# A two-layer graph network on one core: more picked rows by matrix products, and the neighbour search moved behind the first partial maximum

## The chip, the cores and the metric

The kernel runs on one core of a Trainium2 chip. The metric is the device time of one execution in microseconds (us). The time before is the median of three runs.

## What is computed

There are 8 batches of 2048 nodes with 256 features (fp32) and a 0/1 adjacency matrix (int32, about 3% ones). The reference, cut:

```python
# layer 0
h = relu(layernorm(x))
idx = first 25 neighbours of each node, in order of their number   # top_k of -index under the mask
agg = max over those rows of h (0 takes part where a node has 25 neighbours or fewer)
x = x + relu(concat([h, agg]) @ W0 + b0)
# layer 1
h = relu(layernorm(x)) @ W1
e = leaky_relu(s1[:, None] + s2[None, :], 0.4)       # s1 = h @ a1, s2 = h @ a2
att = softmax(where(adj > 0, e, -1e20), axis=1)
x = x + gelu(att @ h)
```

## The kernel before, in words

**Tiles and steps.** The nodes of a batch are 16 tiles of 128. A step (`v = 16 b + t`, t from 0 to 15) finishes tile v of layer 0 and works on layer 1 of the batch before: in steps 0 to 7 two "items" (blocks of 128 columns of the attention) are computed anew for the first 8 row tiles ("first sweep"), in steps 8 to 15 their stored halves are multiplied for the other 8. Batch 0 has no layer 1 beside it, and after the last step a tail does layer 1 of batch 7. Each engine has its own program in a fixed order, written out by hand in functions called `step`; semaphores connect them.

**Gathers.** GpSimd (POOL) does nothing but issue indirect DMAs (L498): for each tile 25 of them, each fetching one neighbour row for all 128 nodes, from a table of h in HBM into `gb[0]` (13 slots) and `gb[1]` (12 slots). Before tile g it waits for `idx_ready` g + 1, and before each of the two parts for `maxed[c]`, since a part's buffer is free once VectorE (DVE) has taken its maximum. The "first maximum" is `chunk_max(0, v + 1)`, gb<-gb at L892, the "second maximum" `chunk_max(1, v)`, hl<-gb, also L892; step v begins on DVE with the second maximum of tile v and holds, near its end, the first maximum of tile v + 1.

**Search.** The neighbour numbers come out of `search` (L833 to L880): interleaved MAX8 and MATCH_REPLACE instructions that find 25 words and, of the tile before, 25 nodes. In step v it ends with the numbers of tile v + 2 (L879). It stands ahead of the normaliser (five small operations, L812 to L821) and of the first maximum.

**Picks.** In batch 0, tiles 1 to 15 fetch only 23 rows by gathers. The last two come from TensorE (PE): `spread` (L1247) copies a neighbour number across partitions, `one_hot` (L899, DVE) compares it with all 2048 node numbers, and `pick` (L1261) multiplies the one-hot matrix with the batch's h rows in SBUF, 16 matrix products into `ps_n`; ScalarE (ACT) copies the result into `gb[1]` (L611, `copy_picks`) and the second maximum waits for that.

**A step on PE** (L1341 to L1386): transposes of h and the maximum (L1350), the product with W0 (L1354, L1355), the attention product of an item (`av`, L1285), transposes of the adjacency signs in two halves (L1235) with picks between, transposes of y (L1369), the search's words (L1270 to L1274), the product with W1 (L1378, L1380), the second attention product. ACT copies each half of the transposed signs out twice (L515, L518) before the next half or the words may be written.

**SyncE (SP)** issues all other DMAs in one fixed order: adjacency rows, x rows (`load_xn` for the next batch's normalisation, used by the statistics at L1162 in steps 6 to 13), halves of the attention items to and from HBM, and results.

Of the kernel before, what the change touches and what calls it, by code (L numbers as in the profile page):

```python
# [69 lines left out]
def graph_layers(nc, x, adj, W0, b0, W1, a1, const_f, const_i, out):  # L70
    ctx = ExitStack()
    with ctx:
# [55 lines left out]
        top2 = [sb(f"top2_{u}", [P, 32], fp32) for u in range(2)]  # L128
# [83 lines left out]
        def picks(g):  # L212

            return 2 if 1 <= g < TILES else 0
# [59 lines left out]
        def _(sp):  # L274
# [71 lines left out]
            def step(b, tb, t, n, a, l, e, w, last, new, old):  # L346
# [15 lines left out]
                if n:  # L362
                    m = (b + 1) * PAIRS + t - N_FIRST

                    sp.wait_ge(hn_stored[u], (b + 1) * 64 + (t - N_FIRST) // 2 * 16)
                    load_xn(m, xn[u][:, :, :], xn_in[u])
# [12 lines left out]
                if l and not (b == NB - 1 and t == 15):  # L379
# [8 lines left out]
                    else:  # L388
                        load_l(tb, b, t + 1, (t + 1) % 2)
                if old and not before and l:  # L390
                    store_p(it - 2, 0)
                if new and sweep:
                    load_p(it + 1, 1) if last and t == 15 else load_p(it, 0)
                if a:
                    sp.wait_ge(S["signed"], v + 5)
                    load_adj(v + 6, u)
                if l:
# [4 lines left out]
                if new and t == 8 and picks_before((b + 1) * TILES) > picks_before(b * TILES):  # L402
                    sp.wait_ge(S["leaky_ready"], b * TILES)
                    for half in range(2):
                        sp.dma_start(val[half][:, :].rearrange("p (k c) -> p k c", c=C),
                                     table[tb][half * HALF:(half + 1) * HALF, :].rearrange("(k p) c -> p k c", p=P)
                                     ).then_inc(S["rows_in"], 16)
                if n:
# [4 lines left out]
                    store_hn(1 - tb, t - N_FIRST, m, u, xn[u][:, :, :])  # L413
# [15 lines left out]
            def round_(b, tb, first=False, last=False):  # L429

                for t in range(TILES):
                    step(b, tb, t, n=0 <= t - N_FIRST < PAIRS and not last, a=not (last and t >= 10),
# [3 lines left out]
                    if not first:  # L436
# [5 lines left out]
                        if t == 9:  # L442
# [62 lines left out]
        def _(act):  # L505
# [255 lines left out]

            round_(0, first=True)
# [8 lines left out]
        def _(dve):  # L771
# [57 lines left out]
            def search(o, a, u, find_words, find_nodes):  # L829
# [23 lines left out]
                if find_nodes:  # L853
                    dve.wait_ge(order, nn)
                    nn = o.mark(V.max(top2[u][:, 0:8], nodes))
                for r in range(1, 4):
# [3 lines left out]
                    if find_nodes:  # L860
                        dve.wait_ge(order, nn)
                        nn = o.mark(V.match_replace(work, top2[u][:, 8 * r - 8:8 * r], nodes if r == 1 else work, 0.0))
# [624 lines left out]
```

## Time and profile before

| | |
|---|---|
| median of three runs | 4220.09 us (4215.88 to 4223.54) |
| profiled execution, its own time | 4237.53 us |
| span of its instructions | 4235.6 us, 46406 instructions |
| granted clock of TensorE, mean | 0.757 |
| busy share of the span | PE 67%, DVE 81%, ACT 48%, POOL 72% |
| gathers | 3166 of the main form, 4 more for the last tile |

The profile is one execution. Busy shares count instructions only: POOL's 0.3 us between two gathers counts as idle. A group of the page ends with the idle time of its engine just before its instructions and with what ended most of it. In a timeline, the first number is the start within the span and the second how long it took; "x16" is several instructions of one line merged; fp32 products have two records each, so a pick's 16 products are x32. In the second column of a merged row the end is that of the last one, and instructions of PE overlap their neighbours by 0.1 to 0.2 us.

### The profile page before, as it was taken

What the parts mean: (1) busy time and instruction counts of PE and PEld (TensorE: products, weight loads), DVE (VectorE), ACT (ScalarE), POOL (GpSimd) and SP (SyncE); (2) the same over time, 40 slices, a digit from 0 to 9 for tenths busy, and PEclk for the clock granted to TensorE, in tenths of its full rate; (3) what the DMA queues carried; (4) which work ended last, traced back from release to release, by engine and by line L of the source; (5) the groups of instructions that cost most, each with busy time, mean ns of one, the idle gap of its engine ahead of it and who ended that gap; (6) DMA issues with size and microseconds to landing.
All of it is one profiled execution on the core that took longest, in us unless ns stands there. A gap on an engine that the chain in (4) does not pass through costs nothing. (4 is left out here: it accounts for less than half of the span.)

```text
span 4235.6 us, 46406 instructions
## 1 busy us (share of the span) xinstructions
PE 2843.2 (67%) x14588; PEld 2155.5 (51%) x14588; DVE 3413.7 (81%) x7244; ACT 2018.3 (48%) x2719; POOL 3053.6 (72%) x3176
## 2 busy tenths in 40 slices
PE   4878846666666666666666666667666666666679
PEld 3666634444444454445544444445444445444458
DVE  6878789966998669986799767997689966898666
ACT  4323356533665236653366424663356632665236
POOL 5776677777777777777777777777777777777740
PEclk9988867777777777777777777767777777777779
DMA  6554566666666666666666666666666666666641
GB/s 221 162 177 151 168 192 212 215 219 221 198 214 212 222 215 205 214 226 223 203 213 205 227 220 199 213 206 223 224 210 214 215 219 209 215 221 194 188 154 49
DMA packets 411355, 856.34 MB, mean 202 GB/s; under 512 B 66851, under 2 KB 247974, under 8 KB 394726
## 3 DMA queue, kind: packets, MB, share of 16 engines
q0 software_dynamic: 152160, 415.70, 31.7%
q1 hardware_dynamic: 258950, 437.67, 30.6%
q8 instruction: 117, 1.92, 0.2%
q14 instruction: 128, 1.05, 0.1%
HBM read 710.50 MB, written 142.61 MB: 201 GB/s over the span
## 5 line engine op out<-in xcount | busy, mean ns | idle before, releaser
L498 POOL DMA_INDIRECT gb<-h_table,idx x3166 | 3048.7, 963 | 1033.6 <-issue 954.6
L1285 PE MATMUL ps_av<-hz,lk 128*128 128x256 f32 x3584 | 1070.1, 464 | 85.9 <-DVE hz L985 85.8
L892 DVE TENSOR_REDUCE hl<-gb 128x256 f32<-128x3328 f32 x127 | 734.8, 5786 | 342.6 <-DMA gb<-h_table,idx 304.0
L1285 PEld LDWEIGHTS ps_av<-hz,lk 128*128 128x128 f32 x3584 | 843.3, 242 | 306.2 <-issue 154.9
L892 DVE TENSOR_REDUCE gb<-gb 128x256 f32<-128x3328 f32 x128 | 748.4, 5847 | 4.8 <-DMA gb<-h_table,idx 4.8
L1354 PE MATMUL ps_l<-w,hcat 128*128 128x256 f32 x1016 | 455.2, 626 | 85.7 <-ACT hcat L654 85.7
L1350 PE MATMUL ps_l<-cf,hl 128*128 128x128 f32 x508 | 112.0, 361 | 573.6 <-issue 493.1
L654 ACT COPY hcat<-ps_l 128x512 f32<-128x512 f32 x127 | 74.5, 586 | 741.6 <-PE ps_l L1350 741.6
L515 ACT ACTIVATE sg<-ps_c 128x1024 bf16<-128x1024 bf16 x256 | 260.2, 1017 | 331.5 <-PE ps_c L1235 320.9
L1354 PEld LDWEIGHTS ps_l<-w,hcat 128*128 128x128 f32 x1016 | 309.5, 319 | 193.2 <-ACT hcat L654 128.5
L1350 PEld LDWEIGHTS ps_l<-cf,hl 128*128 128x128 f32 x508 | 73.0, 180 | 618.6 <-issue 618.6
L598 ACT ACTIVATE ps_n<-val,s2p 128x512 f32<-128x512 f32 x448 | 291.7, 685 | 153.8 <-DVE lk L974 153.7
L1235 PE MATMUL ps_c<-cb,sg 128*128 128x128 bf16 x2048 | 169.8, 230 | 270.6 <-ACT stage L518 240.7
L974 DVE SCALAR_TENSOR_TENSOR lk<-val,ps_n 128x512 f32<-128x512 f32 x448 | 288.5, 684 | 21.0 <-ACT ps_n L598 20.8
L1235 PEld LDWEIGHTS ps_c<-cb,sg 128*128 128x128 bf16 x2048 | 136.2, 102 | 314.5 <-issue 276.9
L948 DVE CUSTOM_DVE_ANT_0 val<-nbt,s_all 128x512 f32<-128x512 bf16 x448 | 282.9, 683 | 1.2 <-DVE s_all L1002 1.0
L1378 PE MATMUL ps_l<-w,h1t 128*128 128x257 f32 x508 | 246.9, 636 | 42.4 <-ACT h1t L679 42.4
L1170 DVE SCALAR_TENSOR_TENSOR x<-ps_l,xl 128x256 f32<-128x256 f32 x127 | 53.6, 422 | 259.4 <-PE ps_l L1355 259.1
L518 ACT ACTIVATE stage<-ps_c 128x1024 uint8<-128x1024 bf16 x256 | 260.0, 1016 | 0.0
L510 ACT ACTIVATE sg<-ad 128x2048 bf16<-128x2048 int32 x128 | 243.7, 1904 | 7.1 <-DMA ad<-in_adj 7.0
L604 ACT ACTIVATE lk<-lk,nb 128x2048 f32<-128x2048 f32 x112 | 223.6, 1997 | 5.3 <-DVE lk L974 5.3
L583 ACT ACTIVATE nbt<-edges 128x2048 bf16<-128x2048 uint8 x112 | 212.7, 1899 | 15.3 <-DVE m_p L948 15.2
(181 smaller groups left out, 4002.2 us busy)
## 6 DMA issues: line engine op xcount, KB each, us to landing
ad<-in_adj SPq DMA_DIRECT2D x128, 1024.0 KB
p_rest<-lk SPq DMA_DIRECT2D x112, 512.0 KB, 3.5
lk<-p_rest SPq DMA_DIRECT2D x112, 512.0 KB, 4.2
gb<-h_table,idx POOLq DMA_INDIRECT x3166
edges_t<-stage SPq DMA_DIRECT2D x32, 1024.0 KB
edges<-edges_t SPq DMA_DIRECT2D x64, 512.0 KB, 6.6
xl<-in_x SPq DMA_DIRECT2D x128, 128.0 KB
hl<-h_table SPq DMA_DIRECT2D x128, 128.0 KB
```

The source lines that it names most:

```text
L498: pool.indirect_dma_start(gb[c][:, s + (c > 0), :], None, table[tb], bass.IndirectOffsetOnAxis(idx[u][:, k:k + 1], 0)).then_inc(gathered[c ...
L510: nc.scalar.activation(sg[:, :], ad[u][:, :], ACT.Sign).then_inc(S["signed"], 1)
L515: nc.scalar.activation(bits[:, tiles, :], sgt.rearrange("p (m n) -> p m n", n=P), ACT.Square).then_inc(S["bits_ready"], 1)
L518: nc.scalar.activation(stage[:, tiles, col:col + P], sgt.rearrange("p (m n) -> p m n", n=P), ACT.Relu).then_inc(S["edges_ready"], 1)
L598: nc.scalar.activation(ps_n[:, k % 2 * PIECE:(k % 2 + 1) * PIECE], val[jj][:, p:p + PIECE], ACT.Relu, scale=1 - SLOPE, bias=s2p[:, bass.ds ...
L892: V.tensor_reduce(dst, gb[c][:, :, :].rearrange("p k c -> p c k"), AX.X, ALU.max).then_inc(maxed[c], 1)
L948: ins = V.tensor_tensor_reduce(out=val[jj][:, p:p + PIECE], in0=nbt[:, p:p + PIECE], in1=s1_all[:, p:p + PIECE], scale=1.0, scalar=-3e38, ...
L974: ins = V.scalar_tensor_tensor(out=q[:, p:p + PIECE], in0=val[jj][:, p:p + PIECE], scalar=SLOPE, in1=ps_n[:, k % 2 * PIECE:(k % 2 + 1) * P ...
L1235: ins = T.transpose(sgt[:, m * P:(m + 1) * P], sg[:, (half * PAIRS + m) * P:(half * PAIRS + m + 1) * P], identb)
L1285: ins = T.matmul(ps_av[:, k * C:(k + 1) * C], lk[jj][:, k * P:(k + 1) * P], hz[jj][:, :], start=False, stop=False)
L1354: T.matmul(ps_l[:, 0:C], hcat[:, k, :], w0[:, k, :], start=k == 0, stop=False)
L1378: T.matmul(ps_l[:, 0:C + 1], h1t[:, k, :], w1[:, k, :], start=k == 0, stop=k == 1)
```

## The change

It does six things.

1. `picks(g)`: tile 0 of batch 0 gets one pick (it had none), tiles 1 to 15 keep two, and in batches 1 to 7 tiles 10 to 15 get one each. POOL issues 43 gathers fewer.
2. For those later picks the h rows of the batch are loaded back from the table into `val[0]` and `val[1]` in step 8, in four loads of 512 KB put between the other DMAs of the step (the kernel before had the code for two loads of 1 MB there, never used). In batches 1 to 7 the one-hot matrix is made in `s1_all`.
3. DVE: in steps 8 to 15, and in all of batch 0, the search stands behind the first maximum. In batches 1 to 7 the one-hot of tile v + 2 is the last thing of step v, ahead of the second maximum of step v + 1. In batch 0 the one-hots of tile v + 1 follow `read_words` early in step v.
4. PE: `spread(v + 2)` follows the products with W1 in step v, ahead of the second attention product; the buffer `top2` is single now. ACT's `copy_picks` for a tile with one pick stands behind the copies of the second sign half.
5. The x rows for the statistics are loaded one step ahead (`n_next`).
6. The addition of the residual to a finished half (`flush`, 4 operations) is moved on DVE from the end of step 9 to the start of step 10, right behind the second maximum; ACT's part of it stays in step 9.

```diff
         def picks(g):
-            return 2 if 1 <= g < TILES else 0
+            if g < TILES:
+                return 2 if g else 1
+            return 1 if g % TILES >= 10 else 0
...
+            def load_rows(b, tb, q):
+                sp.wait_ge(S["leaky_ready"], b * TILES - 1 + q // 2)
+                half = HALF // 2
+                sp.dma_start(val[q // 2][:, q % 2 * half * 2:(q % 2 + 1) * half * 2].rearrange("p (k c) -> p k c", c=C),
+                             table[tb][q * half:(q + 1) * half, :].rearrange("(k p) c -> p k c", p=P)
+                             ).then_inc(S["rows_in"], 16)
...
+                if n_next:
+                    sp.wait_ge(hn_stored[1 - u], (b + 1) * 64 + (t + 1 - N_FIRST) // 2 * 16)
+                    load_xn((b + 1) * PAIRS + t + 1 - N_FIRST, xn[1 - u][:, :, :], xn_in[1 - u])
...
+            def one_hots(g):
+                for i in range(picks(g)):
+                    dve.wait_ge(S["keys_spread"], picked_before(g + 1))
+                    dve.wait_ge(S["picked"], picked_before(g))
+                    V.tensor_tensor(onehot[i].rearrange("p (m n) -> p m n", n=P),
...
+                if fl is not None and t > 8:
+                    flush(o, fl)
...
                 if words:
                     read_words(o, v + 3)
+                if v + 1 < TILES:
+                    one_hots(v + 1)
                 if l:
...
-                    if v < LAST:
-                        for k in range(picks(v + 1)):
-                            one_hot(v + 1, k)
...
-                if nodes:
+                behind = not (new and not sweep)
+                if nodes and not behind:
                     search(o, v + 3, u, words, nodes)
                 if l:
                     normaliser(o, PAIRS + v, u, slice(0 if n else 2, 3))
...
                 if g:
                     chunk_max(o, 0, v + 1)
-                if fl is not None:
+                if nodes and behind:
+                    search(o, v + 3, u, words, nodes)
+                if fl is not None and t < 8:
                     flush(o, fl)
...
+                if TILES <= v + 2 <= LAST:
+                    one_hots(v + 2)
                 if v == LAST:
                     early_leaky(1)
...
-                spread(v + 1)
                 if l:
...
                     ins.then_inc(S["h_done"], 1)
+                if v + 2 <= LAST:
+                    spread(v + 2)
                 if old:
                     av(it - 1, 1)
```

The tile that a step picks for is v + 1: with picks for tiles 10 to 15, steps 9 to 14 hold a pick on PE, and steps 8 to 13 end with a one-hot on DVE.

**On DVE, end of step 10 of batch 3.** Before, from the search's last operations to the second maximum of step 11 (L875 and L879 search, L812 to L821 normaliser, L892 the maxima, L985 scaled rows for the attention product):

```order
L875 TENSOR_TENSOR bt<-topi,ci 128x200
L879 TENSOR_SCALAR idx<-top_0 128x25
L812 TENSOR_TENSOR lt<-rs_0 128x3
L814 SCALAR_TENSOR_TENSOR lt<-mv,lt 128x3
L817 TENSOR_SCALAR lt<-lt 128x3
L819 TENSOR_TENSOR rs<-rs_0,lt 128x3
L821 SCALAR_TENSOR_TENSOR nmr<-mv,rs 128x3
L892 TENSOR_REDUCE gb<-gb 128x256
L985 TENSOR_SCALAR hz<-h_all,rz 128x256
```

Now, the same end of the step (L894 is the search's last operation, L915 the one-hot, L907 the second maximum of step 11):

```order
L889 TENSOR_SCALAR hi<-topi 128x25
L890 TENSOR_TENSOR bt<-topi,ci 128x200
L894 TENSOR_SCALAR idx<-top 128x25
L1002 TENSOR_SCALAR hz<-h_all,rz 128x256
L915 TENSOR_TENSOR s_all<-ps_n,place 128x2048
L907 TENSOR_REDUCE hl<-gb 128x256
```

The normaliser and the first maximum are no longer there: they stand ahead of the search's twenty operations. The one-hot stands between the search and the next second maximum.

**On PE, step 10 of batch 3.** Before:

```order
L1285 MATMUL ps_av<-hz,lk 128x256 x8
L1235 MATMUL ps_c<-cb,sg 128x128 x16
L1369 MATMUL ps_l<-cf,y 128x128 x2
L1270 MATMUL ps_c<-cb,sg 128x16 x16
L1272 MATMUL ps_c<-cb 128x256
L1274 MATMUL ps_c<-cb,sg 128x16 x16
L1378 MATMUL ps_l<-w,h1t 128x257 x2
L1380 MATMUL ps_l<-h1t,wa 128x128 x2
L1285 MATMUL ps_av<-hz,lk 128x256 x8
```

Now:

```order
L1308 MATMUL ps_av<-hz,lk 128x256 x8
L1258 MATMUL ps_c<-cb,sg 128x128 x8
L1284 MATMUL ps_n<-val,s_all 128x256 x16
L1258 MATMUL ps_c<-cb,sg 128x128 x8
L1391 MATMUL ps_l<-cf,y 128x128 x2
L1293 MATMUL ps_c<-cb,sg 128x16 x16
L1295 MATMUL ps_c<-cb 128x256
L1297 MATMUL ps_c<-cb,sg 128x16 x16
L1400 MATMUL ps_l<-w,h1t 128x257 x2
L1402 MATMUL ps_l<-h1t,wa 128x128 x2
L1270 MATMUL ps_n<-cf,top 128x128
L1308 MATMUL ps_av<-hz,lk 128x256 x8
```

A pick (L1284) stands between the two halves of the sign transposes, and the spread of the number of tile v + 2 (L1270) behind the product with W1.

## Rows read from the trace of the kernel before

**Rows 1.** The page: busy times, queue 1, and the costliest group

```profile
PE 2843.2 (67%) x14588; PEld 2155.5 (51%) x14588; DVE 3413.7 (81%) x7244; ACT 2018.3 (48%) x2719; POOL 3053.6 (72%) x3176
...
q1 hardware_dynamic: 258950, 437.67, 30.6%
...
L498 POOL DMA_INDIRECT gb<-h_table,idx x3166 | 3048.7, 963 | 1033.6 <-issue 954.6
```

**Rows 2.** Waits (engine line waited for: us in total, times, longest us)

```profile
DVE bn L1162 <- DMA xn<-in_x: 77.2, 29, 6.9
```

**Rows 3.** Timeline, batch 4, steps 11/12 (start us, us, engine line op, count [idle])

```profile
2463.58 0.95 POOL L498 DMA_INDIRECT gb<-h_table,idx  x1 [0.30 <-issue]
...
2466.48 5.75 DVE L892 TENSOR_REDUCE hl<-gb 128x256 f32<-128x3328 f32 x1 [5.41 <-DMA gb<-h_table,idx]
...
2480.19 0.37 DVE L840 TENSOR_TENSOR cand<-hi,cf 128x200 f32<-128x200 int32 x1
...
2484.21 0.61 PE L1235 MATMUL ps_c<-cb,sg 128*128 128x128 bf16 x8
...
2485.80 0.17 DVE L879 TENSOR_SCALAR idx<-top 128x25 int32<-128x25 f32 x1
...
2486.87 5.83 DVE L892 TENSOR_REDUCE gb<-gb 128x256 f32<-128x3328 f32 x1
...
2486.94 0.61 PE L1235 MATMUL ps_c<-cb,sg 128*128 128x128 bf16 x8 [2.12 <-ACT stage L518]
...
2489.67 0.57 PE L1270 MATMUL ps_c<-cb,sg 128*128 128x16 bf16 x16 [1.59 <-ACT stage L518]
...
2490.94 2.06 PE L1378 MATMUL ps_l<-w,h1t 128*128 128x257 f32 x4
...
2492.80 1.06 PE L1380 MATMUL ps_l<-h1t,wa 128*128 128x128 f32 x4
```

**Rows 4.** Timeline, batches 4 and 5: second maxima, and first sign transposes

```profile
2344.17 5.83 DVE L892 TENSOR_REDUCE hl<-gb 128x256 f32<-128x3328 f32 x1
...
2357.51 0.61 PE L1235 MATMUL ps_c<-cb,sg 128*128 128x128 bf16 x8
...
2372.23 5.76 DVE L892 TENSOR_REDUCE hl<-gb 128x256 f32<-128x3328 f32 x1 [3.91 <-DMA gb<-h_table,idx]
...
2529.76 5.72 DVE L892 TENSOR_REDUCE hl<-gb 128x256 f32<-128x3328 f32 x1 [5.66 <-DMA gb<-h_table,idx]
...
2591.91 5.73 DVE L892 TENSOR_REDUCE hl<-gb 128x256 f32<-128x3328 f32 x1 [5.87 <-DMA gb<-h_table,idx]
...
2885.91 5.80 DVE L892 TENSOR_REDUCE hl<-gb 128x256 f32<-128x3328 f32 x1 [2.67 <-DMA gb<-h_table,idx]
...
2906.32 0.61 PE L1235 MATMUL ps_c<-cb,sg 128*128 128x128 bf16 x8
```

**Rows 5.** Timeline, batch 0, steps 8 to 11

```profile
297.76 5.81 DVE L892 TENSOR_REDUCE hl<-gb 128x256 f32<-128x3328 f32 x1 [3.10 <-ACT gb L611]
...
332.55 5.79 DVE L892 TENSOR_REDUCE hl<-gb 128x256 f32<-128x3328 f32 x1 [2.98 <-ACT gb L611]
...
385.19 5.88 DVE L892 TENSOR_REDUCE gb<-gb 128x256 f32<-128x3328 f32 x1
...
386.23 7.09 PE L1261 MATMUL ps_n<-h_all,edges 128*128 128x256 f32 x32
...
391.82 0.94 POOL L498 DMA_INDIRECT gb<-h_table,idx  x1 [2.47 <-DVE gb L892]
...
394.27 1.11 PE L1378 MATMUL ps_l<-w,h1t 128*128 128x257 f32 x4
...
395.22 0.61 PE L1380 MATMUL ps_l<-h1t,wa 128*128 128x128 f32 x4
...
403.79 2.27 DVE L899 TENSOR_TENSOR s_all<-ps_n,place 128x2048 f32<-128x2048 f32 x1
404.35 0.95 POOL L498 DMA_INDIRECT gb<-h_table,idx  x1 [0.30 <-issue]
```

More of the change, by code:

```diff
@@ L127, in graph_layers @@
         cand2 = sb("cand2", [P, KEEP, WORD], fp32)
-        top2 = [sb(f"top2_{u}", [P, 32], fp32) for u in range(2)]
+        top2 = sb("top2", [P, 32], fp32)
         place = sb("place", [P, TILES], fp32)
@@ L344, in load_p, with step @@
                 sp.dma_start(lk[jj][:, 0:HALF], p_rest[i % 32 - 16]).then_inc(p_in[jj], 16)
-            def step(b, tb, t, n, a, l, e, w, last, new, old):
+            def step(b, tb, t, n, n_next, a, l, e, w, last, new, old):
                 v = b * TILES + t
@@ L393, in step @@
                     load_p(it + 1, 1) if last and t == 15 else load_p(it, 0)
+                if rows:
+                    load_rows(b, tb, 1)
                 if a:
@@ L396, in step @@
                     load_adj(v + 6, u)
+                if rows:
+                    load_rows(b, tb, 2)
                 if l:
@@ L401, in step @@
                     store_p(it - 1, 1)
[L402 to L407, printed above, removed]
+                if rows:
+                    load_rows(b, tb, 3)
                 if n:
@@ L431, in round_ @@
                 for t in range(TILES):
-                    step(b, tb, t, n=0 <= t - N_FIRST < PAIRS and not last, a=not (last and t >= 10),
+                    step(b, tb, t, n=0 <= t - N_FIRST < PAIRS and not last,
+                         n_next=0 <= t + 1 - N_FIRST < PAIRS and not last, a=not (last and t >= 10),
                          l=True, e=(t == 15 and not last) or (not first and t < 7),
@@ L760, in last_batch @@
                                          ).then_inc(bank_gelu, 1)
+            if picks(0):
+                copy_picks(0)
             round_(0, first=True)
@@ L931, in _ @@
             V.engine_nop().then_inc(S["weights_ready"], 1)
+            one_hots(0)
             read_words(o, 1)
@@ L1208, in pair @@
                         one = b == 1
-                        fl = {1: b * 2 - 3, 9: b * 2 - 2}.get(t) if not first and not (one and t == 1) else None
+                        fl = {1: b * 2 - 3, 10: b * 2 - 2}.get(t) if not first and not (one and t == 1) else None
                         step(o, b, i, u, t, n=0 <= t - N_FIRST < PAIRS and not last,
@@ L1429, in _ @@
             pe.wait_ge(S["zeros_ready"], 1)
+            pe.wait_ge(S["consts_in"], 16 * 3)
             for a in range(4):
-                transpose_signs(a, 0)
-                transpose_signs(a, 1)
+                if a == 1:
+                    spread(0)
+                if a == 3:
+                    pick(0, 0)
+                for half in range(2):
+                    transpose_signs(a, half)
                 make_words(a)
-            pe.wait_ge(S["consts_in"], 16 * 3)
+            spread(1)
             pe.wait_ge(S["weights_in"], 16 * 4)
```

33 lines of the change are left out of this document (14 added, 19 removed).

## The prediction

> **What bounds the kernel now.** I read the page first. DVE is busy 81% of the span and POOL 72%, but POOL's costliest group says more: 3166 gathers, 963 ns each, with 1033.6 us of idle time ahead of them of which 954.6 is "issue" [rows 1]. A gather therefore costs about 1.25 us without anybody being waited for (0.95 us busy and 0.30 us of issue, [rows 3]), and 3166 of them fill 4082 of the 4235.6 us. The gathers are the bound: a tile of 25 takes 25 x 1.254 = 31.35 us, and every gather taken away is worth 1.25 us as long as POOL stays the bound. 43 fewer gathers would then be worth 54 us. The question is what comes next behind POOL.
>
> I answer it with the timeline of one step of the second half of a batch [rows 3]. DVE sits idle 5.41 us ahead of the second maximum (it waits for the gathers' data, which come 1.95 us behind the end of the last gather), so at first sight there is room for a one-hot of 2.27 us [rows 5]. But a gather also needs its number (L879) and its free buffer, and the second maximum needs what stands ahead of it on DVE. So I follow the two closed chains that the new order makes, each from one second maximum to the next.
>
> **Chain 1, through the numbers.** In a step where the search stands behind the first maximum, POOL may start the next tile only when gather 13 has landed (1.95 us), the first maximum is taken (5.83), and the search is through (5.8, from 2480.19 to 2485.97) [rows 3], plus POOL's reaction to a release: the first maximum ended at 391.07 and the gather that waited for it started at 391.82, 0.75 us later [rows 5]. That is 14.3 us behind the end of gather 13, and with 13 gathers (16.0 us) a period of 30.3 us. A tile of 24 gathers needs 30.1, so tiles 10 to 15 lose almost nothing by this. A tile of 23, as in batch 0, needs 28.85: there the chain costs 1.4 us a tile.
>
> **Chain 2, through TensorE.** In batches 1 to 7, the second maximum of step v + 1 now stands behind the one-hot of tile v + 2, that waits for the spread of its number on PE, and this stands behind everything that PE does in step v, the pick included. Step v on PE cannot start before the second maximum of step v. So in steps 9 to 13, which have both a pick and a one-hot, the period is at least this sum:
> - from the second maximum to the first sign transposes: 13.3 us at the shortest and 20.4 at the longest [rows 4], 17.7 in the step shown (2466.48 to 2484.21, [rows 3]); the 35 steps of this kind average 16.4, which I take;
> - those transposes, less their overlap: 0.5 [rows 3];
> - the pick: 7.0 (7.09 less overlap) [rows 5]. It takes in the 2.1 us for which PE waits there now [rows 3];
> - from the second half of the transposes to the words, with ACT's two copies: 2.7 (2486.94 to 2489.67) [rows 3];
> - the words: 1.3 (2489.67 to 2490.94) [rows 3];
> - the products with W1: 2.06 + 1.06 in the second half of a batch [rows 3], 1.11 + 0.61 in batch 0 [rows 5]. The first pair is twice the second: TensorE's lower clock level after waits, against the higher one right behind picks. Less overlap 2.9 or 1.5; both fit a pick that is followed by a wait of 2 us, and I take the middle, 2.2;
> - spread and release, 0.35 (my estimate, from half of the pair of transposes or less), and the one-hot 2.27 [rows 5].
>
> Together **32.7 us**, with 32.0 (all fast) and 33.4 (all slow) as ends. That is above 31.35. The saved gather is worth nothing there: POOL would wait for the numbers, because a late second maximum makes the product with W0, the statistics and the first maximum late, one after the other.
>
> **The sum, against the profiled execution's 4237.5 us.**
>
> *Steps 9 to 13.* From the second maximum of step 9 to that of step 14 it took 2529.76 - 2372.23 = 157.5 us [rows 4]. Now 5 x 32.7 = 163.5: +6.0 a batch. The step ahead of them (8) has a one-hot but no pick, and 3.91 us of idle time to hide it in [rows 4]: nothing.
>
> *Steps 14 and 15.* No one-hot at the end, so chain 2 is open. From the second maximum of step 14: statistics done at +13.7 (2480.19), normaliser 0.9 (2485.97 to 2486.87), 0.6 for the roots on ACT between them (an estimate from three operations of its kind), first maximum at +15.2, maximum and search 11.6, POOL's reaction 0.75: the 25 gathers of the next batch's tile 0 start at +27.6, last 31.05, land 1.95 later: 60.6. Before it was 2591.91 - 2529.76 = 62.15 [rows 4]: -1.6.
>
> So +4.4 a batch, 26 for six batches. In batch 7 steps 12 and 13 have no sign transposes any more and fall below 30.3 each; I put the batch at +1. **+27.**
>
> *Batch 0.* Tile 0 saves one gather: -1.25. Tiles 1 to 8 go from 28.85 to 30.3: +11. The two steps that took 34.8 us (332.55 - 297.76, [rows 5]) did so because the statistics' x rows came late, the longest such wait being 6.9 us of 77.2 in all [rows 2]; loaded a step ahead, those waits go, and the step falls to the chain of its two picks, some 30.5: -8.6 for the two; the other five save 0.4 each, since y no longer waits behind the search. **-1** in all. The rest of the 77.2 us lay beside the wait for the product with W0 and is worth nothing.
>
> *Rows in four loads.* 2.1 MB a batch. Queue 1 moved 437.67 MB in 30.6% of the span [rows 1], so one batch's rows keep all 16 DMA engines busy for 6.2 us. Hidden entirely they cost 0, entirely in the way 7 x 6.2 = 43. Step 8 has slack on the side of the numbers (its tile has 25 gathers), so I take 1 us a batch: **+7**.
>
> *At nothing:* the residual in step 10 (4 operations of about 0.7 us): on DVE it stands where DVE would otherwise wait for the product with W0, ahead of the statistics that end at +13.7; if that cover went, 2.7 us a batch. The spread: 0.3 us of PE, counted above. copy_picks: it comes on ACT behind the sign copies, some 2 us ahead of the second maximum.
>
> 27 - 1 + 7 = +33: 4270.5 for such an execution. The profiled one was 17.4 us above the median shown, so **4253** for the median, 0.8% slower.
>
> **A rule that speaks against it from another side.** The one-hot reads 2048 elements in fp32 on DVE while POOL issues gathers. In batch 0 such a one-hot started at 403.79, and the gather that started inside it took 0.95 us as always [rows 5]; all gathers that ran beside the 30 one-hots took 0.945 to 0.950.
> The Trainium skill, "SBUF — State Buffer", section "SBUF: two separate sides", in its box on DVE blocking DMAs of the GpSimd queue, says that DVE instructions that use the port pair shared with GpSimd keep it from writing descriptors until they end. By that rule each one-hot could hold a gather back by its length; this row disagrees for this form, whose first operand is in PSUM.
>
> **Rivals.**
> *F, faster: POOL stays the bound.* If PE's clock stays at its upper level because it is busier, the first term of chain 2 falls to its shortest, 13.3, and the last ones to the fast values: 28.9 us, below chain 1's 30.3. Then six tiles of 30.3 and one of 31.35 replace 219.7 us (2591.91 - 2372.23): -6.6 a batch, -46 in all; 4220 - 46 - 1 + 7 = 4180. For it: the rows behind picks in batch 0 run at the fast clock. Against: PE still has to wait for each second maximum at the start of a step, and in batch 0 it starts its steps slowly too, picks or not. It decides at a period of 31.8, where the batch comes out even. Chance 0.20.
> *D: the four loads.* The extra 2.1 MB fall into the half step with most traffic and delay the gathers' data by their full 6.2 us a batch: 4253 + 36 = 4289. Against: the queue has gaps between its loads. Chance 0.10.
> *L: the one-hots block gathers.* Matters only under F: 42 x 2.27 = 95 us more, 4275. Chance 0.03.
> *Nothing new:* that the picks are not made can be excluded by the order of instructions.
>
> **How the numbers follow.** My forecast has 0.60, with its ends at 32.0 and 33.4 us a step (4230 to 4277). About 0.2% can be told from no change, 8.4 us. Of the 0.60, 0.48 lie above that, 0.10 within, 0.02 below; F gives 0.19 faster, 0.01 same; D and L are slower; the 0.07 left are spread. Faster 0.24, same 0.14, slower 0.62. The range reaches from F, 4180, to D, 4289; on either side of it lies about a tenth.
>
> **What would show it.** In the trace of the changed kernel: second maxima of steps 9 to 14 about 32.7 us apart, with DVE's idle time ahead of the one-hot, ended by PE's spread, and POOL waiting for the numbers some 2.5 us a tile; in batch 0 tiles 30.3 us apart from the first on; no waits for x rows at the statistics. A POOL without waits in tiles 10 to 15, 30.1 to 30.3 us apart, would prove me wrong, as would one-hots that find their spread done.

## The result, and the profile after

The changed kernel takes **4267.18 us** (median of 4 runs, 4262.52 to 4277.3); the kernel before took 4221.82 us beside it (4 runs, 4215.88 to 4225.97). The ratio is 1.0109, with a 95% interval of 1.0096 to 1.0121: the change makes the kernel 1.1% slower. The profiled execution took 4277.3 us with a span of 4275.5, against 4237.53 and 4235.6 before: 39.9 us of span to explain.

From the page of the changed kernel (granted clock of TensorE, mean 0.789):

```profile
PE 3050.1 (71%) x16050; PEld 2362.4 (55%) x16050; DVE 3504.7 (82%) x7287; ACT 2028.5 (47%) x2762; POOL 3001.4 (70%) x3133
...
q1 hardware_dynamic: 273734, 452.35, 31.5%
...
L511 POOL DMA_INDIRECT gb<-h_table,idx x3124 | 2997.7, 960 | 1122.0 <-issue 936.7
```

There are 42 gathers of the main form fewer than in [rows 1] (the 43rd is one of the last tile's form), and busy plus issue time fell from 4003 to 3934 us. But the idle time that is not issue grew from 79 to 185 us: POOL now waits, and what it had saved is spent on that. The waits of the changed kernel (engine, buffer and line, what it waited for: us in total, times, longest us) say for whom:

```profile
POOL gb L511 <- DVE idx L894: 125.8, 59, 5.6
POOL gb L511 <- DVE gb L907: 30.2, 50, 2.7
...
DVE s_all L915 <- PE ps_n L1270: 127.3, 42, 6.9
DVE gb L907 <- DMA gb<-h_table,idx: 88.0, 31, 5.4
DVE hl L907 <- DMA gb<-h_table,idx: 71.0, 47, 4.1
```

POOL waits 59 times for its numbers (before: 0.6 us in all). By place, 76.4 of these 125.8 us fall in steps 9 to 13, 29.7 in batch 0 and 15.7 in steps 14 and 15. DVE waits in front of each of the 42 later one-hots for the spread on PE. No statistics wait for x rows any more ([rows 2] had 77.2 us of that). The 304.0 us that the second maximum waited for the gathers' data before have shrunk to 71.0: this slack is what the change used up. Of the 88.0 us that the first maximum waits for data, 58.8 fall in batch 0 and 20.8 in steps 14 and 15, none in steps 9 to 13.

One step of the slow pattern, batch 2, step 11, on DVE (start, length, operation, idle time before):

```profile
1421.76 2.29 DVE L915 TENSOR_TENSOR s_all<-ps_n,place 128x2048 f32<-128x2048 f32 x1 [4.86 <-PE ps_n L1270]
1423.97 5.76 DVE L907 TENSOR_REDUCE hl<-gb 128x256 f32<-128x3328 f32 x1
...
1439.04 5.88 DVE L907 TENSOR_REDUCE gb<-gb 128x256 f32<-128x3328 f32 x1
...
1450.44 0.17 DVE L894 TENSOR_SCALAR idx<-top 128x25 int32<-128x25 f32 x1
...
1455.72 2.29 DVE L915 TENSOR_TENSOR s_all<-ps_n,place 128x2048 f32<-128x2048 f32 x1 [4.85 <-PE ps_n L1270]
1457.93 5.75 DVE L907 TENSOR_REDUCE hl<-gb 128x256 f32<-128x3328 f32 x1
```

and on PE:

```profile
1436.45 5.32 PE L1308 MATMUL ps_av<-hz,lk 128*128 128x256 f32 x16
1441.61 0.61 PE L1258 MATMUL ps_c<-cb,sg 128*128 128x128 bf16 x8
1442.05 7.13 PE L1284 MATMUL ps_n<-val,s_all 128*128 128x256 f32 x32
1449.02 0.61 PE L1258 MATMUL ps_c<-cb,sg 128*128 128x128 bf16 x8
...
1451.75 0.54 PE L1293 MATMUL ps_c<-cb,sg 128*128 128x16 bf16 x16 [1.89 <-ACT stage L531]
...
1452.85 1.56 PE L1400 MATMUL ps_l<-w,h1t 128*128 128x257 f32 x4
...
1455.05 0.64 PE L1270 MATMUL ps_n<-cf,top 128*128 128x128 f32 x2
```

This is the closed chain that the prediction calls chain 2, link by link: second maximum to the first sign transposes 17.64 us, the transposes less their overlap 0.44, pick 6.97, second transposes to words 2.73, words 1.10, W1 products 2.20, spread to one-hot 0.67, one-hot 2.21. That makes 33.96, and the second maxima stand 33.96 apart (1423.97, 1457.93). Meanwhile POOL's last gather of a tile ends at 1446.68 and the next starts at 1450.88, after a wait:

```profile
1445.74 0.94 POOL L511 DMA_INDIRECT gb<-h_table,idx  x1 [0.30 <-issue]
1450.88 0.94 POOL L511 DMA_INDIRECT gb<-h_table,idx  x1 [4.20 <-DVE idx L894]
```

The same steps of batch 4 run on another level. There DVE and PE have

```profile
2486.81 5.75 DVE L907 TENSOR_REDUCE hl<-gb 128x256 f32<-128x3328 f32 x1
...
2515.27 2.29 DVE L915 TENSOR_TENSOR s_all<-ps_n,place 128x2048 f32<-128x2048 f32 x1 [2.14 <-PE ps_n L1270]
2517.47 5.75 DVE L907 TENSOR_REDUCE hl<-gb 128x256 f32<-128x3328 f32 x1
...
2498.65 3.72 PE L1308 MATMUL ps_av<-hz,lk 128*128 128x256 f32 x16
2502.20 0.61 PE L1258 MATMUL ps_c<-cb,sg 128*128 128x128 bf16 x8
2502.65 7.12 PE L1284 MATMUL ps_n<-val,s_all 128*128 128x256 f32 x32
...
2513.45 1.11 PE L1400 MATMUL ps_l<-w,h1t 128*128 128x257 f32 x4
...
2514.84 0.39 PE L1270 MATMUL ps_n<-cf,top 128*128 128x128 f32 x2
```

and the period is 30.66 (2486.81 to 2517.47): 15.39 for the first link and 1.39 for the W1 products. The view by windows has what differs. Its columns are the window, its length, the busy us of PE, PE's weight loads, DVE, ACT and POOL, each with its count, then the granted clock of TensorE, the DMA share and GB/s:

```profile
1423.97:1436.40 12.43, 7.62 (x23) 4.89 (x21) 7.01 (x6) 2.39 (x2) 9.38 (x11) 0.72 0.92 296
1436.40:1441.80 5.40, 5.40 (x21) 4.40 (x21) 4.56 (x11) 0.41 (x2) 4.06 (x5) 0.69 0.36 109
1441.80:1457.93 16.13, 14.24 (x102) 12.33 (x100) 11.28 (x29) 6.70 (x12) 9.31 (x10) 0.89 0.53 185
2486.81:2498.60 11.79, 6.48 (x20) 4.24 (x18) 7.00 (x6) 2.39 (x2) 8.83 (x10) 0.71 0.98 301
2498.60:2502.40 3.80, 3.80 (x21) 3.25 (x21) 2.97 (x11) 0.41 (x2) 2.83 (x3) 1.00 0.37 115
2502.40:2517.47 15.07, 13.18 (x105) 11.51 (x103) 12.93 (x29) 6.70 (x12) 10.98 (x12) 1.00 0.64 215
```

At the start of the step the granted clock is alike, 0.72 and 0.71. From the attention product on, with the same instructions, it is 0.69 and 0.89 in one pattern and 1.00 in the other. Each pattern repeats itself from step to step: batches 2 and 6 have four steps of 34.0 us, batches 1, 4 and 5 mostly 30.1 to 30.9. Step 9 belongs to neither: it takes 32.4 to 32.5 us in six of seven batches.

In the tables below a step goes from one second maximum to the next. Means of batches 1 to 6, in us:

| | step 8 | 9 to 13 | 14 + 15 | 0 to 7 | whole batch | batch 0 | batch 7 |
|---|---|---|---|---|---|---|---|
| before | 28.5 | 157.2 | 62.8 | 261.8 | 510.3 | 488.3 | 445.3 |
| after | 31.5 | 161.5 | 59.8 | 263.5 | 516.1 | 487.5 | 450.5 |
| difference | +3.0 | +4.3 | -3.0 | +1.7 | +5.8 | -0.8 | +5.2 |

Six batches give +35, batch 7 +5.2, batch 0 -0.8, the start -1.0, the end +1.3.

### The profile page after: what moved, and what is told of

It reads as the page before. It is cut to its first block and busy times, and to the rows that moved or that the text cites. A ratio compares the mean times of both kernels' runs of the same rounds, so it can differ in the third digit from the quotient of the medians.

```text
span 4275.5 us, 49615 instructions
## 1 busy us (share of the span) xinstructions
PE 3050.1 (71%) x16050; PEld 2362.4 (55%) x16050; DVE 3504.7 (82%) x7287; ACT 2028.5 (47%) x2762; POOL 3001.4 (70%) x3133
## 3 DMA queue, kind: packets, MB, share of 16 engines
q1 hardware_dynamic: 273734, 452.35, 31.5%
q0 software_dynamic: 150096, 410.06, 30.8%
## 5 line engine op out<-in xcount | busy, mean ns | idle before, releaser
L511 POOL DMA_INDIRECT gb<-h_table,idx x3124 | 2997.7, 960 | 1122.0 <-issue 936.7
L1308 PE MATMUL ps_av<-hz,lk 128*128 128x256 f32 x3584 | 1047.3, 457 | 100.0 <-DVE hz L1002 99.9
L1308 PEld LDWEIGHTS ps_av<-hz,lk 128*128 128x128 f32 x3584 | 823.9, 236 | 314.1 <-issue 169.3
L907 DVE TENSOR_REDUCE gb<-gb 128x256 f32<-128x3328 f32 x128 | 750.4, 5863 | 88.0 <-DMA gb<-h_table,idx 88.0
L907 DVE TENSOR_REDUCE hl<-gb 128x256 f32<-128x3328 f32 x127 | 735.0, 5787 | 79.0 <-DMA gb<-h_table,idx 71.0
L1284 PE MATMUL ps_n<-val,s_all 128*128 128x256 f32 x1344 | 299.1, 381 | 0.0
L1284 PEld LDWEIGHTS ps_n<-val,s_all 128*128 128x128 f32 x1344 | 252.3, 190 | 32.7
L1400 PE MATMUL ps_l<-w,h1t 128*128 128x257 f32 x508 | 215.3, 566 | 42.5 <-ACT h1t L692 42.5
```

The costliest lines, as they stand in the source:

```text
L511: pool.indirect_dma_start(gb[c][:, s + (c > 0), :], None, table[tb], bass.IndirectOffsetOnAxis(idx[u][:, k:k + 1], 0)).then_inc(gathered[c ...
L907: V.tensor_reduce(dst, gb[c][:, :, :].rearrange("p k c -> p c k"), AX.X, ALU.max).then_inc(maxed[c], 1)
L1284: ins = T.matmul(picked_rows[i], onehot[i][:, m * P:(m + 1) * P], rows_of(b, m), start=m == 0, stop=m == TILES - 1)
L1308: ins = T.matmul(ps_av[:, k * C:(k + 1) * C], lk[jj][:, k * P:(k + 1) * P], hz[jj][:, :], start=False, stop=False)
```

## The experiments

Theory A is the prediction's: the chain over TensorE, with its one-hot at the end of the step, sets the period of steps 9 to 13. Its rivals say that the loss comes from the row loads and from the gathers' data. The kernel before ran beside each group, and ratios are against it: 4221.15 us (12 runs) beside the first four, 4220.88 (21) beside the next four, 4221.98 (7) beside the three after those, 4223.72 (13) beside the last.

**e1: the one-hot early in the step, in all batches** (as in batch 0):

```diff
-                if v + 1 < TILES:
+                if v < LAST:
                     one_hots(v + 1)
...
-                if TILES <= v + 2 <= LAST:
-                    one_hots(v + 2)
```

> Edit: in batches 1 to 7 the one-hot for tile v + 1 is made early in step v, behind read_words (as in batch 0), no longer at the end of step v - 1; all else as in the changed kernel. Theory A (in steps 9 to 13 the second maximum waits behind the one-hot, that for the spread, that for the pick and all of PE's step): the chain opens, PE's spread no longer stands ahead of the second maximum, and steps 9 to 14 fall from 32.3 us in the mean to the chain through the numbers, 30.3; with steps 14 and 15 together that is 213 us for tiles 10 to 0 where the changed kernel has 221: 7 x 8 = 56 us less than the changed kernel, 4211 us, 11 below the kernel before. Rival B (the four loads of rows or the place of the search cost the time): those stay, so the time stays at 4255 to 4267 us.

Measured: 4261.35 us, ratio 1.0096 (1.0062 to 1.013), in the range that the rival named: 6 us below the change, which is within the noise. Theory A alone does not hold. The steps do fall to 30.0 us where nothing disturbs them (batch 4: 30.1 three times running), so the chain over TensorE is gone; but something else has come in its place. Steps 9 to 13 together win 6.3 us a batch against the change (155.1), and steps 14 and 15 lose 4.9 (64.7):

```profile
POOL gb L511 <- DVE idx L894: 95.0, 49, 5.3
...
DVE gb L907 <- DMA gb<-h_table,idx: 269.5, 66, 10.0
```

The first maximum (`gb`) waits 66 times for its gathers' data, up to 10 us. With the search behind it, that makes the numbers late, and POOL with them. By place, 107.7 of the 269.5 us fall in steps 9 to 13 and 89.3 in steps 14 and 15, where the change had none and 20.8.

**e2: no late picks** (`picks` returns 0 from batch 1 on; the row loads go too):

```diff
-            return 1 if g % TILES >= 10 else 0
+            return 0
```

> Edit: no picks in batches 1 to 7 (25 gathers for each tile there, no loads of rows, no late one-hots and spreads); search, x rows, residual and batch 0 as in the changed kernel. Theory A: steps 9 to 15 go back to about 31.35 us, step 8 to 28.5: 4222 to 4234 us. Rival B (search behind the first maximum costs the time in batches 1 to 7 as well): 4255 or more, as the search stays where it is.

Measured: 4230.57 us (8 runs), ratio 1.0022 (1.0006 to 1.0038). The late picks with their loads cost 37 us; what is left of the change is about neutral.

**e3: e2 with the row loads made and waited for**, though nothing reads them:

```diff
-                rows = new and t == 8 and picks_before((b + 1) * TILES) > picks_before(b * TILES)
+                rows = new and t == 8
...
+                if new and t == 12:
+                    dve.wait_ge(S["rows_in"], 64 * b)
```

> Edit: as the one without late picks, but the four loads of 512 KB in step 8 of batches 1 to 7 are made, and nobody but a wait in step 12 asks for them. Theory A with 2.5 us a batch for the loads (step 8 took 31.5 us in the mean where it had taken 28.5, and the gathers' data landed 5 to 6 us behind the last gather there, where it had been 2 to 3): 17 us more than the kernel without late picks. If the 3 us of step 8 come from the one-hot and the spread instead: no more than 3 us more than that kernel. If the full 6.2 us a batch of the queue were in the way: 43 more.

Measured: 4274.89 us, ratio 1.0125 (1.0108 to 1.0142): 44 us above e2, as much as if the bytes lay fully in the way. But the loss is not where the loads are. (The profiled execution of e3 took 4293.4 us, 18.5 above the median, so that its steps show more of the loss than a middling execution would.) Against e2, step 8 grows by 2.6 us and step 9 gives that back (28.5 us in place of 31.1); steps 11 to 15 are 0.9 to 2.8 us longer each in batches 1 to 6. The timeline of step 10 of batch 2 shows why, on DVE:

```profile
1391.49 5.80 DVE L907 TENSOR_REDUCE hl<-gb 128x256 f32<-128x3328 f32 x1 [1.40 <-DMA gb<-h_table,idx]
...
1413.16 5.76 DVE L907 TENSOR_REDUCE gb<-gb 128x256 f32<-128x3328 f32 x1 [9.07 <-DMA gb<-h_table,idx]
```

on SP's queue and on POOL:

```profile
1405.04 0.32 SPq L354 DMA_DIRECT2D lk<-p_rest  x1
1405.41 0.43 SPq L278 DMA_DIRECT2D ad<-in_adj  x1
...
1405.26 0.95 POOL L511 DMA_INDIRECT gb<-h_table,idx  x1 [0.30 <-issue]
...
1424.88 0.95 POOL L511 DMA_INDIRECT gb<-h_table,idx  x1 [3.62 <-DVE idx L894]
```

SP issues 1.5 MB, a probability tile and an adjacency tile, at 1405.0, just as POOL issues the last gather of the first part (1405.26 to 1406.21). The first maximum can start only at 1413.16, 6.95 us behind that gather's end, where [rows 3] had 1.95 for such a landing. The numbers are late, and POOL waits 3.62. The next steps start in the same phase, and so it repeats: in five steps running the adjacency tile's load is issued 0.8 to 2.1 us ahead of the end of the 13th gather, and the data come 5.6 to 7.0 us behind that end. Late landings are no matter of the row loads alone: the first maximum waits 384.1 us for data in e3 and 193.1 in e2, which has none.

**e4: a late pick that multiplies 1 block of 16.** Its 15 other products are left out, so what it picks in batches 1 to 7 is incomplete; all waits, loads and one-hots stay:

```diff
-                for m in range(TILES):
+                blocks = TILES if b == 0 else 1
+                for m in range(blocks):
```

> Edit: the picks of batches 1 to 7 multiply one block of 128 nodes instead of 16, so the picked row is right only where the 25th neighbour lies in that block (15 of 16 products are left out); spreads, one-hots, loads and the order stay. Theory A: PE's step is 6.5 us shorter, chain 2 falls below 28, steps 9 to 13 to the 30.3 us of the chain through the numbers: 7 x 8 = 56 us less than the changed kernel, 4211 us. If the one-hot on DVE or the search's place were the cost and not PE's chain: no change from 4267 us.

Measured: 4202.31 us, ratio 0.996 (0.9946 to 0.9974), 65 us below the change. Steps 9 to 13 take 30.2 us in the mean, close to the 30.1 of 24 gathers, and DVE waits 31.4 us for the spread in place of 127.3. So the pick's length on PE does stand in the chain of the change. But e1, which takes the whole chain away, gives only 6 us of this, and it has the search behind the first maximum just as e4 has. In e4 that maximum waits 143.6 us for data, against 269.5 in e1; why is taken up under e9.

The next idea is that there are two chains, and each can hide the other. In e1 the search stands behind the first maximum, so the numbers follow straight from the landing. With the search ahead of it, as before the change, a landing that is up to 5.8 us late would cost the numbers nothing.

**e5: the search ahead of the first maximum everywhere**, the rest as in the change:

```diff
-                behind = not (new and not sweep)
+                behind = False
```

> The change with the search ahead of the first maximum in every step, as in the kernel before; late picks, one-hots, row loads and all else as in the change. Theory A (in steps 9 to 13 the chain of the picks over TensorE, one-hot behind the search, sets the period of 30.7 or 34.0 us; POOL's numbers are not the bound there): the numbers come earlier, but the period stays, 4255 to 4275 us. Theory C (with the search behind, gathers that land 5 us late delay the numbers of the next tile and so POOL; ahead of the first maximum they hide behind 5.8 us of search): 20 us or more are gained, 4245 us or less.

Measured: 4237.07 us (10 runs), ratio 1.0042 (1.0015 to 1.0069): 30 us won, as Theory C said. Of the 44.4 us of span, 13.4 are won in batch 0 (487.5 to 474.1), where the prediction itself had 11 us for the search behind; the expectation under Theory A had left that out. The rest is less certain: the ten executions reach from 4214.75 to 4261.63 us, and the profiled one has one batch in the 34.0 us pattern where the change's has two, each some 12 us longer than the other batches. POOL no longer waits for numbers (0.3 us in all), but DVE still waits 134.2 us for the spread, and batch 4 still has steps of 34.0. In such a step (34.0 us, from 2461.22) the numbers are ready at +19.5 in place of +26.6, and the one-hot is late all the same. POOL now waits for the buffer instead, 106.1 us in all, since the first maximum stands behind the search.

**e7: both, e1 with the search ahead.**

> e1_onehot_early (one-hot of the next tile early in the step in all batches) with the search ahead of the first maximum in every step. Theory C: e1 was 4261 us because late landings (6 to 7 us behind the last gather of the first part in place of 1.8) delayed the numbers; with the search ahead they are hidden, POOL is the bound, and the time is 4190 to 4225 us. Rival: the row loads take time from the gathers themselves, whatever the order of VectorE: 4245 us or more, POOL's gathers wait for data through VectorE all the same.

Measured: **4178.14 us**, ratio 0.9913 (0.9886 to 0.994), faster than both kernels and below the range that Theory C gave. Its waits:

```profile
DVE hl L907 <- DMA gb<-h_table,idx: 246.6, 66, 11.1
...
POOL gb L511 <- DVE gb L907: 45.9, 46, 3.4
...
DVE gb L907 <- DMA gb<-h_table,idx: 20.2, 16, 2.8
```

POOL's wait for numbers is 1.2 us in all. Steps 11 to 14 take 30.0 to 30.4 us, what 24 gathers take (30.1). DVE's timeline of batch 4, step 12:

```profile
2421.00 5.83 DVE L907 TENSOR_REDUCE hl<-gb 128x256 f32<-128x3328 f32 x1 [5.16 <-DMA gb<-h_table,idx]
2427.35 2.28 DVE L915 TENSOR_TENSOR s_all<-ps_n,place 128x2048 f32<-128x2048 f32 x1
...
2438.70 5.84 DVE L907 TENSOR_REDUCE gb<-gb 128x256 f32<-128x3328 f32 x1
...
2450.06 5.74 DVE L907 TENSOR_REDUCE hl<-gb 128x256 f32<-128x3328 f32 x1 [5.26 <-DMA gb<-h_table,idx]
```

The one-hot waits for nothing, and the second maximum waits more than 5 us for the gathers: DVE has slack again.

**e8: e2 with the search ahead** (no late picks):

> e2_no_late_picks (4231 us) with the search ahead of the first maximum in every step: what is left of the change is the first batch's picks, the first row load one step early and the residual in step 10. Theory C: the search behind the maximum alone cost e2 part of its time, so this is 4205 to 4225 us. Rival: the order of the search is neutral and e2's time is what the kernel gives without late picks, 4226 to 4236 us.

Measured: 4203.27 us, ratio 0.9966 (0.9953 to 0.9978), 27 us below e2 and 2 below Theory C's range; in the profiled executions 10.9 us of it lie in batch 0. With e13, the last experiment, these kernels make a table:

| median, us | search behind (in the change's steps) | search ahead |
|---|---|---|
| late picks, one-hot at the end | 4267 (the change) | 4237 (e5) |
| late picks, one-hot early | 4261 (e1) | **4178 (e7)** |
| no late picks | 4231 (e2) | 4203 (e8) |
| no late picks, row loads | 4275 (e3) | 4207 (e13) |

An early one-hot wins 6 us with the search behind and 59 with it ahead; the search ahead wins 30 with a late one-hot and 83 with an early one. In each row, 11 to 15 us of what the search ahead wins come from batch 0.

**e9: e3 with the bulk loads held back** until the first maximum has its data:

```diff
+                if new and sweep and 9 <= t < 15:
+                    sp.wait_ge(maxed[0], v + 3)
                 if new and sweep:
                     load_p(it + 1, 1) if last and t == 15 else load_p(it, 0)
```

> e3_loads_alone (4275 us) with SP's loads of a probability tile and of an adjacency tile in steps 9 to 14 of batches 1 to 7 held back until the first maximum of the next tile is done, so that they can't run beside the last gathers of the first part. Theory P (phase: after the row loads these 1.5 MB fall on the last gathers of the first part and delay their landing in each following step): most of the 44 us over e2 comes back, 4230 to 4250 us. Rival (the row loads' own bytes and the waits for them cost it, or held loads come late for ScalarE and TensorE): 4265 us or more.

Measured: 4226.95 us (10 runs), ratio 1.002 (1.001 to 1.0031): 48 us won by one wait more, below even the expected range. The same step of batch 2, SP and the first maximum:

```profile
1404.47 0.32 SPq L354 DMA_DIRECT2D lk<-p_rest  x1
1404.84 0.43 SPq L278 DMA_DIRECT2D ad<-in_adj  x1
...
1398.60 5.84 DVE L909 TENSOR_REDUCE gb<-gb 128x256 f32<-128x3328 f32 x1 [3.40 <-DMA gb<-h_table,idx]
```

The loads go out when the maximum is done. The first maximum's waits for data fall from 384.1 us in e3 to 83.0, POOL's for numbers from 121.4 to 43.6. So e3's 44 us go away when two other loads no longer meet the gathers. How the row loads bring about the bad phase is not shown step by step. Nor was e2 run with the same wait, so what part of the 48 us it would win there too is not known.

All traces together bear the phase out. Take tiles 9 to 15 of batches 1 to 7 in the fourteen kernels, and of their first maxima those that waited for data. Where the adjacency tile's load was issued between 3 us ahead of the end of the 13th gather and 1 us behind it, 60 cases, the data came 5.8 us behind that end in the median, and in 53 of them over 4 us. In the 137 others it was 1.8 us in the median, and over 4 us in 7. Such meetings are 25 of 39 cases in e3, 13 of 39 in e1, 10 of 34 in e2, but 1 of 35 in e4. So e4, with the search behind, is spared most of the late landings, and e1 is not; the order on DVE does not settle by itself whether a kernel's steps meet the loads. What puts a kernel's steps in one phase or the other was not tested.

**e10: the change with the same loads held back.**

> The change with only the loads of a probability tile and of an adjacency tile in steps 9 to 14 held back until the first maximum of the next tile is done. In the change's own trace the picks' chain over TensorE sets steps 10 to 13 at 30.7 or 34.0 us, and little is lost to late landings there. Theory P plus A: about a tenth of e9's gain of 48 us or a few us more, 4250 to 4270 us, since the chain of the picks stays. Rival (late landings are the larger part of the change's loss too): 4235 us or less.

Measured: 4262.84 us, ratio 1.0099 (1.0081 to 1.0116). As expected it gives next to nothing here: in the change the chain over TensorE holds the step up first.

**e11: e7 with the same loads held back.**

> e7_early_ahead (4178 us) with the same loads held back. Theory: with the search ahead of the first maximum late landings are already hidden behind 5.8 us of search, so holding the loads brings nothing on POOL and may cost up to 10 us through items that come later: 4174 to 4190 us. Rival (landings still delay the second maximum and with it step 15 and what follows, DVE hl<-DMA waits 247 us in e7): 4170 us or less.

Measured: 4196.8 us, ratio 0.9936 (0.9919 to 0.9953), above the expected range. The median is 19 us over e7's, while the intervals of the two ratios still overlap. The second maximum waits 279.3 us for data (246.6 in e7); it would fit that the held loads now fall on the second part's gathers, but this wasn't tested.

**e12: e7 with two late picks a tile.**

```diff
-            return 1 if g % TILES >= 10 else 0
+            return 2 if g % TILES >= 10 else 0
```

> e7_early_ahead with two picks in place of one in tiles 10 to 15 of batches 1 to 7: 42 gathers less (52 us of POOL), and TensorE gets 16 products more a tile (4 us or more at the upper clock, 7 us at the lower), VectorE 2.3 us more. Theory (POOL is the bound of e7 in steps 9 to 15 at 30.0 us a tile, while TensorE and VectorE have room): steps of 28.8 us and 4130 to 4160 us. Rival (TensorE's and VectorE's work of a step, 25 to 28 us each without picks, becomes the bound as it did in the change): steps of 30 to 34 us and 4178 us or more.

Measured: 4181.04 us, ratio 0.9896 (0.9879 to 0.9912): no difference to e7 that can be told. 42 further gathers are gone, and the time is the rival's; but the waits show another bound than it named:

```profile
DVE hl L907 <- ACT gb L624: 241.1, 55, 10.3
...
POOL gb L511 <- DVE gb L907: 103.0, 63, 8.7
```

The second maximum now waits for ACT's copy of the picked rows, and POOL more than before for the first maximum (`gb`), which frees the buffer of the first part. Steps 11 to 15 do fall to 29.1 to 29.3 us, but step 9 grows to 35.4. (The 4 us that the expectation gives a pick at the upper clock are too few: at a granted clock of 1.00 it took 7.12 in the change.)

**e13: e3 with the search ahead.**

> e3_loads_alone (no late picks, but the four row loads made and waited for in step 12; 4275 us) with the search ahead of the first maximum in every step; equally e8_no_picks_ahead (4203 us) plus the row loads. Theory: the late landings that the loads bring are hidden behind the search, and what stays is step 8, which is 2.8 us longer in e7 than in e8 (31.2 against 28.4 us): 4203 + 7 x 2.8 = 4223 us, 4210 to 4235. Rival (the loads cost their 44 us whatever stands behind the first maximum): 4247 us or more.

Measured: 4206.86 us (10 runs), ratio 0.9961 (0.9951 to 0.9971), below the expected range: the row loads that cost 44 us in e3 cost 4 here. Step 8 is 31.1 us against 28.4 in e8, but step 9 gives it back (28.3 against 30.9). The first maximum waits 11.0 us for data in the whole kernel, against 384.1.

## Why the prediction was right, and where its steps missed

The sign, the size and the place hold: slower, 1.1% where 0.8% was forecast, with the chain over TensorE in steps 9 to 13 as the named cause, seen link by link and confirmed by e4. But the sum agrees only because terms that are off cancel, which is luck, and one cause was missed.

*POOL is the bound before.* Right: e7's 24-gather tiles take 30.0 to 30.4 us as soon as the other waits are gone, and e7 gains. The 4082 us are too many, though: they take in 79 us of waits, without which the gathers fill 4003.

*Chain 2, 32.7 us (32.0 to 33.4).* The mechanism is right, the size is right only as a mean. Step 9 lies between the ends; from step 11 on the period takes one of two values outside them, 30.7 and 34.0, with TensorE at its upper level from the attention product on (granted 1.00) or in part below (0.69, 0.89). The ends had moved only the products with W1 and held the first link at its mean, though it had ranged from 13.3 to 20.4. The first link, taken as 16.4, is 15.39 or 17.64; the W1 products, taken as 2.2, are 1.39 or 2.20; the spread's 0.35 is 0.43 or 0.67. With 30.1 to 30.9 in 13 of the 30 steps of batches 1 to 6, the five steps cost +4.3 a batch and not +6.0.

*Chain 1, 30.3 us.* Its search term holds, its landing term does not. The 1.95 us from one row was taken as the landing, but beside bulk loads it is 6.95 (e3), and such landings are frequent enough that e1's first maximum waits 269.5 us. The step of the prediction that failed is this one: it counted what the search behind the first maximum does to a step in which the data are on time, and gave the chain no term for late data. The chain has no slack, so late landings become waits of POOL: 95.0 us for numbers in e1, 1.2 in e7. In the change itself little of this shows, because chain 2 holds steps 9 to 13 first: its first maximum waits for no data there, and holding the loads back (e10) changed the time by 4 us. So the miss hardly touches the forecast; it would have spoilt the rival F and the remedy of e1. The 83 us between e1 and e7 are not all of this kind either: 12 lie in batch 0, where the slower chain had been forecast, and POOL's stops without a releaser (last section) sum to 32.5 us in e1 and 13.6 in e7. POOL's reaction, taken as 0.75 from a maximum, is 0.27 to ready numbers (L894 ends at 1450.61, the gather starts at 1450.88).

*Step 8: nothing.* Missed: +3.0 a batch. It is the row loads: step 8 is 28.2 and 28.4 us in e2 and e8, which have none, and 30.8 to 31.9 in every kernel that has them.

*Rows in four loads: 1 us a batch.* It is about 3 in step 8. Whether it stays depends on what follows: with the search ahead step 9 gives it back (+4 us in all, e13 to e8), with the search behind it grows to the 44 us of rival D (e3 to e2), though not by D's mechanism: most of it went when two other loads were held out of the bad phase (e9). In the change itself step 9 gives nothing back (33.1 us, before 32.9); that chain 2 holds it there is the likely reason.

*Steps 14 and 15: -1.6.* Measured -3.0: step 14 takes 27.4 us. That POOL has the tile's gathers nearly done when chain 2 opens would fit; the second maxima of these steps hardly wait for data (3.1 us in all in batches 1 to 6).

*Batch 0: -1 with tile 0.* Measured -1.8 (start -1.0, batch -0.8), and its two large terms, which cancel, are confirmed apart: the search behind costs 13.4 (e5; forecast 11), the rest of the edits gain 15.6 (e8: 472.7 against 488.3; forecast 10.6 without tile 0). The waits for x rows are gone.

*Batch 7: +1.* Measured +5.2: it fell into the 34.0 us pattern in steps 10 and 11, and step 8 has its 3.1. *Steps 0 to 7: nothing.* Measured +1.7 a batch, 10 us for the six. Two of POOL's stops fall there, 4.3 us in batch 2 and 4.2 in batch 6, and the step behind each took 35.6 and 34.4 us where the kernel before had 31.7 and 31.9: 6.4 of the 10 us. The rest stays open. The other kernels with late picks have 260.0 to 263.5 there, and e1, with 263.5, and e7, with 260.0, do not differ in what steps 0 to 7 of batches 1 to 7 execute.

*Residual, spread, copy of the picks: nothing.* The residual is named by no wait, the copy by two (4.4 us, both in batch 0). DVE's 127.3 us of waiting for the spread are chain 2 itself: the spread's own part of it is the 0.43 or 0.67 above. The copy becomes the bound with two picks (e12).

*Rival L, one-hots that hold gathers back.* No sign of it in the 42 new one-hots either: the 82 gathers that started inside them took 0.94 to 0.96 us. The one at 1421.76 ran till 1424.05, and the gather that started inside it took its usual time:

```profile
1423.23 0.95 POOL L511 DMA_INDIRECT gb<-h_table,idx  x1 [0.30 <-issue]
```

The Trainium skill, "SBUF — State Buffer", section "SBUF: two separate sides", ties the blocked descriptors to VectorE operations in a two-port performance mode, and names an fp32 copy within SBUF as one. The prediction stretched that rule to the one-hot, which reads one operand from PSUM and one from SBUF; the 0.95 us of this row agrees with the page and not with the stretched rule.

*Rival F, 4180.* Its condition, a POOL that stays the bound, could be had, but by undoing two parts of the change (e7, 4178.14) and not by the clock: where the clock was at 1.00 the period was 30.7 and not 28.9, with a first link of 15.39 and not 13.3. That the two times agree is partly chance; e7's batches fall by 6.8 us (6.6 under F), but its batch 0 by 16.5.

## What to carry to other kernels

Before an operation is put behind a wait for data, ask how late these data come at worst beside the bulk loads, not what one clean step shows: 5.8 us of search ahead of the maximum were an absorber, and turning them round cost 30 us with a late one-hot and 83 with an early one, 12 or 13 of them in batch 0. Where two closed chains have nearly the same period, undoing one alone can show next to nothing (the early one-hot won 6 us alone, the search ahead 30, both 89), so try the pair before a theory is dropped. And look at how the loads lie against the gathers in each kernel: e4 and e1 both relieve the same chain and differ by 59 us, with 1 and 13 such meetings. When a resource is relieved, place the work that relieves it (here the one-hot) at the point of the step where its engine waits anyway.

## What the runs showed of the hardware

- Gathers land late when a bulk load is issued beside them: 6.95 us behind the last one instead of 1.95 in the steps shown, 5.8 instead of 1.8 in the median of 60 and 137 cases, and a step that is timed so often repeats itself. One wait on SP that moves 1.5 MB a few us later made e3 48 us faster.
- The same steps ran in two self-repeating patterns, 30.7 and 34.0 us, with granted clocks of 1.00 and of 0.69 to 0.89 over the same instructions from the attention product on, and 0.71 and 0.72 ahead of it. The faster pattern had 4.64 us of idle PE ahead of its first product of the step, the slower 4.13, so the length of this wait doesn't tell them apart; what tips a batch into one of them wasn't found.
- POOL stood still in the middle of a tile without any releaser that the profile shows, in the change and in every kernel whose late tiles have fewer gathers: up to 4.3 us in the change and 17.2 in all, up to 6.8 in e1 and 8.9 in e12. In the change:

```profile
1127.19 0.95 POOL L511 DMA_INDIRECT gb<-h_table,idx  x1 [0.30 <-issue]
1132.42 0.94 POOL L511 DMA_INDIRECT gb<-h_table,idx  x1 [4.29 <-issue]
```

In the change and in e1, e4, e5, e7, e10 and e11 such stops fall on the same six of POOL's gathers (those with 841, 1051, 1470, 2417, 2627 and 3046 gathers ahead of them, in some on one more). The kernel before and the ones without late picks have no issue time over 0.9 us. What POOL does in them stays open.
